# Order of the first loads: image pieces, constants, and what TensorE waits for

**Trace summary.** One profiled execution on the slowest core, in us unless ns is written; L12 is line 12 of the kernel. 1 busy time (PEld: TensorE's weight loads), 2 busy tenths in 40 slices (PEclk: granted clock), 3 DMA queues, 4 the chain that ended last, 5 costly groups with the idle time before them and its releaser, 6 DMA issues.

```text
span 3755.9 us, 96392 instructions
## 1 busy us (share of the span) xinstructions
PE 3207.3 (85%) x36896; PEld 2769.6 (74%) x36896; DVE 2799.0 (75%) x4768; ACT 2131.5 (57%) x4401; POOL 2230.8 (59%) x2052
## 2 busy tenths in 40 slices
PE   2576989889898998989898898989989898998887
PEld 1355878778787877878787787877778787777776
DVE  1148788887778778777877877787787878778863
ACT  1233656666465656656565565656656575665554
POOL 0277767576665657665665766656576665757700
PEclk9977999999899999999999998999999999999999
DMA  4693947557393755739376583947648393753300
GB/s 149 212 337 110 313 132 243 189 181 241 108 296 116 234 190 176 243 114 286 120 233 194 155 260 99 295 128 228 203 149 265 101 301 122 225 183 95 93 4 7
DMA packets 682088, 688.13 MB, mean 183 GB/s; under 512 B 76156, under 2 KB 599408, under 8 KB 665072
## 3 DMA queue, kind: packets, MB, share of 16 engines
q1 hardware_dynamic: 583280, 412.66, 35.8%
q0 software_dynamic: 98304, 268.57, 22.3%
HBM read 406.34 MB, written 274.73 MB: 181 GB/s over the span
## 4 chain that ended last, share of the span: by engine, by line
PE 49%; DVE 23%; ACT 10%; issue 7%; DMA 5%; SPq 3%; POOL 2%; ACTq 0%; DVEq 0%; POOLq 0%
PE hb L607 10%; PE yb L622 8%; PE st L462 6%; DVE kv_sb L1057 5%; DMA img<-x_dram 5%; PE xa L395 5%; PE hb L480 4%; ACT hid L923 4%; DVE wbuf L1057 3%; PE xt L395 3%; PE cb L395 2%; POOL gath L369 2%; PE xa L417 2%; DVE xg L1057 2%; SPq L325 2%
## 5 line engine op out<-in xcount | busy, mean ns | idle before, releaser
L369 POOL DMA_INDIRECT gath<-corner_map,idx x2048 | 2230.6, 1089 | 1333.3 <-issue 736.0
L1057 DVE TENSOR_TENSOR wbuf<-gath,w 128x1024 f32<-128x1024 f32 x512 | 617.8, 1222 | 178.0 <-PE st L462 110.5
L923 ACT ACTIVATE hid<-hb 128x1024 f32<-128x1024 f32 x512 | 525.1, 1026 | 335.1 <-PE hb L607 325.1
L607 PE MATMUL hb<-xgT,w 64*128 64x128 f32 x8192 | 624.6, 293 | 105.5 <-ACT kv_sb L719 101.0
L607 PEld LDWEIGHTS hb<-xgT,w 64*128 64x128 f32 x8192 | 537.5, 196 | 206.0 <-issue 204.2
L622 PE MATMUL yb<-hid,w 128*64 128x128 f32 x8192 | 582.0, 284 | 93.2 <-ACT hid L923 44.9
L622 PEld LDWEIGHTS yb<-hid,w 128*64 128x64 f32 x8192 | 456.9, 140 | 180.8 <-ACT hid L923 102.5
L462 PE MATMUL st<-id_sb,wbuf 128*128 128x128 f32 x3328 | 433.0, 282 | 58.4 <-issue 36.3
L395 PE MATMUL xa<-id_sb,img 128*128 128x128 f32 x2048 | 358.7, 303 | 121.3 <-DVE outb L1407 58.9
L462 PEld LDWEIGHTS st<-id_sb,wbuf 128*128 128x128 f32 x3328 | 370.4, 144 | 89.5 <-issue 63.4
L719 ACT ACTIVATE rows<-xa 128x512 f32<-128x512 f32 x512 | 306.4, 598 | 224.8 <-PE xa L395 222.9
(11 more groups left out here) (192 smaller groups left out, 4124.9 us busy)
## 6 DMA issues: line engine op xcount, KB each, us to landing
corner_map<-rows SPq DMA_DIRECT2D x224, 1024.0 KB
img<-x_dram SPq DMA_DIRECT2D x128, 1024.0 KB
gath<-corner_map,idx POOLq DMA_INDIRECT x2048
corner_map<-rows SPq DMA_DIRECT2D x32, 960.0 KB
out_dram<-outb SPq DMA_DIRECT2D x32, 256.0 KB
interp_sb<-interp_dram SPq DMA_DIRECT2D x1, 1024.0 KB
w<-w_dram SPq DMA_DIRECT2D x1, 512.0 KB
w<-w_dram SPq DMA_DIRECT2D x2, 252.0 KB
```

What stands on the lines that cost most here:

```text
L369: pool.indirect_dma_start(gath[s][:, p, :], None, corner_maps[par].rearrange("y x c -> (y x) c"), bass.IndirectOffsetOnAxis(idx[par][:, g, ...
L607: last = mm(hb[:, a * 512 + n * F:a * 512 + (n + 1) * F], w1[half, 4 * h + n, :], xgT[half, 4 * h + n, :], start=True, stop=True)
L923: nc.scalar.activation(hid[:, :, :, :].rearrange("p a n f -> p (a n f)"), hb[:, :], ACT.Relu).then_inc(h_relu, 1)
L1057: return V.tensor_tensor(out_, a, b, op)
```

**Starting point.**

| | before |
|---|---|
| median of three runs | 3750.1 us |
| profiled execution | 3757.71 us |
| span of the profile | 3755.9 us |
| TensorE busy | 3207.3 us (85%) |
| VectorE busy | 2799.0 us (75%) |
| ScalarE busy | 2131.5 us (57%) |
| GpSimd busy | 2230.8 us (59%) |
| mean DMA rate | 183 GB/s |

**Reference program.**

```python
def reference(x, ...):          # x: 32 images, 64 channels, 128 x 128, float32
    h = tok(x, ...)             # q_feat = bilinear sample of x at a 32 x 32 grid
                                # queries = q_feat @ W_q.T
                                # off = (gelu(layer_norm(q_feat @ W_o1 + b_o1)) @ W_o2 + b_o2) * 4
                                # sampled = bilinear sample of x at 8 points of each query
                                # softmax attention of 8 heads over the 8 points
    h = h + attn(layernorm(h), ...)   # linear attention, 4 heads of 32, memory keys and values
    h = h + ffn(layernorm(h), ...)    # 16 experts, top 2, layer norm
    return h                    # 32 x 1024 x 64
```

**Change tried.** SyncE issues the identity, then piece 0 and piece 1 of the first pair. The other constants come from a generator: interp first, then 14 constants ahead of each of the next stores, until they are all issued. TensorE waits for the identity alone ahead of piece 0, for interp ahead of the first interpolation, and for all constants, and VectorE's work on them, ahead of the queries. Between the shown parts of the generator its order is that of before.

```diff
+CONSTS_A_CHUNK = 14
...
+        ident_in = sem("ident_in")
+        interp_in = sem("interp_in")
...
-            sp.wait_ge(consts_ready, 1)
-            const(id_sb[:, :], ident)
-            for a in range(2):
-                const(id2[a * C:(a + 1) * C, :], ident[0:C, 0:C])
-            const(interp_sb[:, :], interp)
-            const(ref_sb[:, :], ref)
...
+            def constants():
+                sp.dma_start(interp_sb[:, :], interp).then_inc(interp_in, 16)
+                sp.wait_ge(consts_ready, 1)
+                for a in range(2):
+                    const(id2[a * C:(a + 1) * C, :], ident[0:C, 0:C])
+                    yield
+                const(ref_sb[:, :], ref)
+                yield
+                const(mask_sb[:, :], headmask)
+                yield
...
+                const(w2[:, :], w2_in)
+                yield
...
-            def body(n, par, out1=True, out0=True):
+            def body(n, par, out1=True, out0=True, consts=iter(())):
 
                 for k in range(CHUNKS):
                     load(n, k)
+                    if k:
+                        for _ in itertools.islice(consts, CONSTS_A_CHUNK):
+                            pass
                     if k:
                         store(n, par, k - 1)
                     if k == 5 and out1:
...
-            body(0, 0, out1=False, out0=False)
+            sp.dma_start(id_sb[:, :], ident).then_inc(ident_in, 16)
+            body(0, 0, out1=False, out0=False, consts=constants())
+            assert 16 * count[0] == NCONST_INC, count[0]
             body(1, 1, out1=False, out0=False)
...
+                        if k == 0 and not past(n, 1, 0):
+                            pe.wait_ge(interp_in, 16)
...
-            pe.wait_ge(consts_in, NCONST_INC)
-            pe.wait_ge(consts_ready, 2)
+            pe.wait_ge(ident_in, 16)
             for k in range(CHUNKS):
                 for _ in chunk(0, k):
                     pass
+            pe.wait_ge(consts_in, NCONST_INC)
+            pe.wait_ge(consts_ready, 2)
             for _ in queries(0):
                 pass
...
-NCONST_INC = 16 * (5 + 8 + 16 + 8 + 6 + 26 + 2)
+NCONST_INC = 16 * (3 + 8 + 16 + 8 + 6 + 26 + 2)
```

More of the change, by code:

```diff
@@ L1 @@
+import itertools
 import math
@@ L272, in _ @@
[L272 to L294, removed]
+            def constants():
[8 more added lines that the diff above has]
+                yield
+                const(desc_sb[:, :], descend)
+                yield
+                for j in range(2):
+                    const(wqo[j * C:(j + 1) * C, j * C:(j + 1) * C], wqT)
+                    yield
+                    const(wqo[j * C:(j + 1) * C, 2 * C + j * O1:2 * C + (j + 1) * O1], wo1)
+                    yield
+                    const(wkv[j * C:(j + 1) * C, 0:C], wkT)
+                    yield
+                    const(wkv[j * C:(j + 1) * C, C:2 * C], wvT)
+                    yield
+                for t in range(TILES):
+                    const(wo2bd[t * O1:(t + 1) * O1, t * 16:(t + 1) * 16], wo2)
+                    yield
+                    const(b2bd[t * E:(t + 1) * E, t * C:(t + 1) * C], b2_in)
+                    yield
+                for dst, src, n in ((bo1_sb, bo1, O1), (lng_sb, lng, O1), (lnb_sb, lnb, O1), (bo2_sb, bo2, 2 * PT),
+                                    (bout, bout_in, C), (gout, gout_in, C), (gamma, gamma_in, C), (beta, beta_in, C)):
+                    const(dst[:, 0:n], src.rearrange("(a n) -> a n", a=1).to_broadcast([128, n]))
+                    yield
+                for a in range(2):
+                    of = w1_in.rearrange("c (q a f) -> c q a f", a=2, f=F)
+                    const(w1[a * C:(a + 1) * C - 1, :, :], of[0:C - 1, :, a, :])
+                    yield
+                    const(w1[(a + 1) * C - 1:(a + 1) * C, :, :],
+                          b1_in.rearrange("(o q a f) -> o q a f", o=1, a=2, f=F)[:, :, a, :])
+                    yield
+                    const(ek[a * C:(a + 1) * C - 1, :, :], of[C - 1:C, :, a, :].to_broadcast([C - 1, E // 2, F]))
+                    yield
+                for a in range(2):
+                    half = slice(a * C, (a + 1) * C)
+                    first = wqkv_in[0:1, :].to_broadcast([C, 3 * HID])
+                    for to, n0, n1 in ((0, 0, 1), (1, 1, 2), (2, 1, 3)):
+                        cols = slice(n0 * HID, n1 * HID)
+                        const(wqkv[half, to:to + n1 - n0, :].rearrange("c n d -> c (n d)"), wqkv_in[:, cols])
+                        yield
+                        const(wrow[half, to:to + n1 - n0, :].rearrange("c n d -> c (n d)"), first[:, cols])
+                        yield
+                    const(gpre[half, 0:1], gpre_in.rearrange("(n a) -> n a", a=1))
+                    yield
+                    const(gpre[half, 1:2], gpre_in[0:1].rearrange("(n a) -> n a", a=1).to_broadcast([C, 1]))
+                    yield
+                    const(gatew2[a * C:(a + 1) * C - 1, :], gatew[0:C - 1, :])
+                    yield
+                    const(gatew2[(a + 1) * C - 1:(a + 1) * C, :], gateb.rearrange("(a n) -> a n", a=1))
+                    yield
+                    const(gates[0][a * C:(a + 1) * C - 1, 0, :], gatew[C - 1:C, :].to_broadcast([C - 1, E]))
+                    yield
+                const(mk_sb[:, :], mk_in)
+                yield
+                const(mvT[:, 0:HID], mvT_in)
+                yield
+                const(wout[:, 0:C], wout_in)
+                yield
+                const(w2[:, :], w2_in)
+                yield
```

**Forecast.** The prediction took the kernel to be bound by its own start, with TensorE idle until 58.94 us. An earlier start of 49 us less 15 us for the groups saves 34 us: 3750 - 34 = 3716 us, range 3700 to 3738 us.

**Effect.** Change in run time: -0.76%.

The changed kernel takes 3724.1 us (median; 3718.7 to 3726.5) against 3752.5 us of the kernel before on the same chip: ratio 0.9924, 95% interval 0.9909 to 0.9938, or 28.4 us less (by the interval 23 to 34 us). The profiled execution took 3726.52 us.

What follows compares the result with a forecast made beforehand.

Steps and rivals of the forecast that it cites:

- The head start: At the kernel's start: TensorE begins once identity and piece 0 are there, at about 10 us instead of 58.94, 49 us earlier.
- the gain passes to the end nearly whole: Behind the start: nothing later is tied to an absolute time, so what the start gives reaches the end nearly whole.
- VectorE's preparation of the constants hides under the last pieces: Before the queries: VectorE's 12 us of work on the constants then lie under the last pieces.
- The cost of the groups of 14 constants: Between piece loads: SyncE's turn becomes about 15 us instead of 9.8 in four groups, costing 3 to 4 us each, 15 in all.
- hides in slack: In SyncE's longer turns: part of the later loads' slip is absorbed, so only 3 to 4 us a group were counted.
- The forecast of 34 us: Whole kernel: 49 us of earlier start less 15 us for the groups, 34 us saved, 3716 us.
- the constants' bytes find room: DMA during the pieces: the longer turns leave room for the constants' some 2.5 MB, about 9 us.
- The way to the slower side: Constants behind full queues issue at 2 us each, four groups add about 100 us, time near 3800 us; slower given 0.05.

**Why the prediction was right in direction and size, and which term was off.**

The main cause: the kernel's start was a queue of issues. SyncE spent 39.9 us on issuing constants before the first image piece, and TensorE waited for them and for 12 us of VectorE's work, until 58.94 us. With the pieces first it starts at 6.38 us, and of these 52.6 us, 30.8 reach the queries and 28.4 the time (3752.5 to 3724.1 us, ratio 0.9924). The other 21.7 us are SyncE's issue time again, now between the loads.

- The head start, said to be 49 us: right, 52.6 us. Piece 0 alone, without stores ahead of it, was there 5.2 us after its issue, and I had taken about 9. The order makes most of it: with the old order and only the later waits TensorE started at 48.99 us, 9.95 us earlier, and the kernel took 3742.6 us (3747.9 us for the kernel before beside it, ratio 0.9978).
- That the gain passes to the end nearly whole: right for this change. Queries, first gather and span moved by 30.8, 30.9 and 31.2 us; the median moved by 28.4, with an interval of 23 to 34 us. That it holds for every microsecond at the start is not shown: a kernel whose queries and first gather came another 9 us earlier, because GpSimd issued most of the constants, was no faster.
- That VectorE's preparation of the constants hides under the last pieces: right. It ends at 89 us, and the queries start at 106.46 us.
- The cost of the groups of 14 constants put between a load and the next store, said to be 3 to 4 us each and 15 us in all: mechanism right, size too small. It is 21.7 us; against the same gaps between pieces of before the four groups cost 4.1, 7.3, 6.9 and 3.5 us. SyncE's turn, from one load to the next, was said to be about 15 us, and it was 14.5 to 16.8. But 15 less the 9.8 us that a piece took before is 5.2 us a group, 21 us in all, and from that I took off a part that "hides in slack". The slack of SyncE was already inside the 9.8 us, so it was counted twice. The 15 itself was helped by luck: its 4.9 us for a load was the longest of the six loads before (2.9 to 4.9 us), and the constants of a group, taken as 8 us, took 7.9 to 9.3.
- The forecast of 34 us is as near as it is because two misses run against each other: the head start was 3.6 us larger than said, and the cost of the groups 6.7 us.
- That the constants' bytes find room: right in this kernel. The DMA engines are 0.68 to 0.93 busy where the pieces slip, and with some 2 MB of constants left out the queries came only 2.4 us earlier. It did not hold for a burst: when GpSimd issued the constants at once, piece 2 took 20.7 us to land instead of 9.7, and 11.2 us with the bytes left out.
- The way to the slower side, constants at 2 us each behind full queues: did not come. A group took 7.9 to 9.3 us, some 0.6 us a constant; the first one behind a load took 1.2 to 1.3 us. What was held up, under GpSimd's burst, was a pair of SyncE's stores: 13.4 us to issue.

That issue time is the cause was shown from three sides. With all constants in one group behind pieces 0 and 1, the load of piece 2 was issued only at 46.12 us and TensorE stood 30.6 us before it, with the DMA engines 0.13 to 0.34 busy until 42 us; the queries came 8.7 us later than with groups of 14, and the kernel took 3732.3 us (3747.9 us for the kernel before beside it). With 55 constants issued by GpSimd the long gaps between the later pieces were gone and the queries started at 97.44 us instead of 106.46. With some 2 MB of the constants left out as well they started at 88.15 us, against 104.09 us with the same bytes issued by SyncE: 15.9 us for the issues alone. That the move to GpSimd also puts the transfers on another queue does not explain this: in SyncE's order the late pieces landed 9.7 to 9.8 us after their issue, but for one with 11.6, so it was mostly their issue that was late. What stays open is how much the move to GpSimd is worth in the time with all bytes: it measured 3725.8 us against 3754.8, ratio 0.9923 (0.9896 to 0.9950), too wide for the 9 us that its trace shows. Whether a paced issue from GpSimd would keep the 9 us without the burst was not tried.

**What to carry to other kernels.**

Count the issues in front of the first transfer that the work needs: here 71 transfers, most of them of 64 KB or less, took 39.9 us of one engine's order. Move what is needed late behind what is needed first, and when it goes between the turns of a running pipeline, compare the new turn of the issuing engine with the period: here the period already held the slack, so the whole excess of the turn, 21.7 us in all, was lost. Handing issues to an idle engine takes them out of the order, but here the bytes then came at once, and that was a second limit: piece 2 landed after 20.7 us instead of 9.7.

**What the runs showed of the hardware that was not expected.**

GpSimd issued the plain transfers as fast as SyncE did: 55 constants from 4.17 to 34 us, about 0.5 us each, where I had allowed 1.25 us (its gathers in the kernel before went out 1.25 us apart). Under that burst the DMA engines showed a busy share of 0.92 to 1.08 at 193 and 224 GB/s, where a share of 0.97 had given 294 GB/s with pieces alone, in the kernel before: a full busy share is no fixed rate. And an issue can be held up: the second of a pair of SyncE's stores took 12.95 us to issue under the burst, and 3.8 us at the same place when 2 MB of the constants were left out.
